# Norms of a gated layer moved into the layer before it, and its input scaling moved from VectorE to GpSimd

**Profiler page.** One profiled execution on the slowest core, in us unless ns is written; L12 is line 12 of the kernel. 1 busy time (PEld: TensorE's weight loads), 2 busy tenths in 40 slices (PEclk: granted clock), 3 DMA queues, 4 the chain that ended last, 5 costly groups with the idle time before them and its releaser, 6 DMA issues.

```text
span 1499.6 us, 31749 instructions
## 1 busy us (share of the span) xinstructions
PE 1372.1 (92%) x10706; PEld 1098.3 (73%) x10706; DVE 876.5 (58%) x1845; ACT 742.3 (49%) x2813; POOL 417.9 (28%) x566
## 2 busy tenths in 40 slices
PE   5867799999999689999989999989988999998899
PEld 4744455455545379999968888869977888887899
DVE  2545556665666775676455555566654555556664
ACT  1324554665566652222475655563336656657432
POOL 1114554565556410000032322230001322323000
PEclk9988998899989899999999999999999999999999
DMA  4203000000000020000100000002001000000000
GB/s 160 71 21 116 5 5 1 5 4 0 4 4 1 1 93 1 0 0 1 57 5 5 4 7 3 0 2 92 0 1 61 5 4 3 3 3 2 8 21 28
DMA packets 13494, 30.30 MB, mean 20 GB/s; under 512 B 2528, under 2 KB 9056, under 8 KB 12768
## 3 DMA queue, kind: packets, MB, share of 16 engines
q1 hardware_dynamic: 13408, 29.23, 5.5%
HBM read 27.13 MB, written 2.10 MB: 19 GB/s over the span
## 4 chain that ended last, share of the span: by engine, by line
PE 62%; issue 20%; POOL 8%; DVE 7%; ACT 2%; DMA 0%; SPq 0%; DVEq 0%; POOLq 0%; ACTq 0%
PE bank L885 54%; PE bank L898 8%; POOL p L1811 3%; POOL xT L1811 1%; POOL kbd L1811 1%; DVE nmax L1372 1%; DVE pT L1271 1%; DVE xn L1347 1%; DVE stats L1301 1%; POOL rstd L1774 1%; DVE xn L1351 1%; ACT p L1623 0%; DMA p<-in_media 0%; DVE kbd L1444 0%; POOL o L1811 0%
## 5 line engine op out<-in xcount | busy, mean ns | idle before, releaser
L1372 DVE TENSOR_REDUCE nmax<-bank 128x4 f32<-128x512 f32 x256 | 164.6, 684 | 108.0 <-PE bank L885 107.4
L1271 DVE COPY pT<-bank 128x512 f32<-128x512 f32 x256 | 164.4, 680 | 103.8 <-PE bank L898 103.7
L885 PE MATMUL bank<-w_ff_rounded,hT_rounded 128*128 128x256 f32 x944 | 218.1, 286 | 7.4 <-ACT w_ff_rounded L1737 2.6
L1623 ACT ACTIVATE p<-bank,nmax 128x128 f32<-128x128 f32 x512 | 180.0, 379 | 80.3 <-DVE nmax L1372 80.3
L1811 POOL TENSOR_TENSOR p<-p,rshare 128x512 f32<-128x512 f32 x128 | 132.2, 1054 | 281.9 <-DVE rshare L1379 281.6
L885 PE MATMUL bank<-xT_rounded,w_ff_rounded 128*128 128x256 f32 x864 | 196.2, 284 | 3.5 <-issue 2.4
L885 PE MATMUL bank<-xT_rounded,kbd_rounded 128*128 128x256 f32 x608 | 172.6, 284 | 0.0
L885 PE MATMUL bank<-xn_rounded,w_ff_rounded 128*128 128x256 f32 x608 | 172.0, 283 | 0.0
L885 PEld LDWEIGHTS bank<-w_ff_rounded,hT_rounded 128*128 128x128 f32 x944 | 163.5, 193 | 9.0 <-ACT v L1560 3.0
L885 PE MATMUL bank<-kbd,hT 64*128 64x128 f32 (+2 forms) x1280 | 150.8, 364 | 4.2 <-ACT p L1623 4.0
L885 PEld LDWEIGHTS bank<-xT_rounded,w_ff_rounded 128*128 128x128 f32 x864 | 148.7, 192 | 4.6 <-issue 3.1
(11 more groups left out here) (165 smaller groups left out, 2998.5 us busy)
## 6 DMA issues: line engine op xcount, KB each, us to landing
ctxT<-in_ctxT SPq DMA_DIRECT2D x32, 128.0 KB, 2.4
w_ff<-in_w1b SPq DMA_DIRECT2D x6, 640.0 KB, 6.5
w_att<-in_w2a SPq DMA_DIRECT2D x1, 3072.0 KB
w_att<-in_w3a SPq DMA_DIRECT2D x1, 3072.0 KB
w_att<-in_w1a SPq DMA_DIRECT2D x1, 2304.0 KB
hT<-in_xT SPq DMA_DIRECT2D x8, 256.0 KB, 3.1
o<-in_x SPq DMA_DIRECT2D x8, 256.0 KB, 2.9
w_ff<-in_w2b SPq DMA_DIRECT2D x1, 2048.0 KB, 7.6
```

The source lines that it names most:

```text
L885: return pe.matmul(dst, lhsT, rhs, start=first, stop=last)
L1271: dve.tensor_copy(dst, src).then_inc(sems[s[0], "copied"], 1)
L1372: dve.tensor_reduce(nmax[:, s[4], :], bank[:, :].rearrange("p (h t) -> p h t", h=QUAD), AX_X, ALU.max, negate=True).then_inc(sems[s[0], "m ...
L1623: t = act.activation(p[:, part], bank[:, part], ACT.Exp, bias=nmax[:, g, j:j + 1], accum_out=rsum[:, g, j:j + 1])
```

**Timings so far.**

| | us |
|---|---|
| median of 3 runs | 1501.8 (1501.39 to 1508.01) |
| the profiled execution | 1501.73, span 1499.6 |
| TensorE busy, 0 to 60 us / 60 to 120 us (memory layer) | 40.35 / 45.15 of 60 each |
| TensorE busy, 200 to 300 / 300 to 400 / 400 to 500 us (gated layer) | 93.70 / 93.64 / 93.15 of 100 each |
| GpSimd busy, 200 to 300 us | 54.65 of 100 |
| VectorE busy, 200 to 300 us | 61.11 of 100 |

**Task.**

```
# layer 0, memory
memory_proj = einsum('bme,de->bmd', memory, W_mem)
attn = softmax(einsum('bnd,bmd->bnm', x, memory_proj) / sqrt(D))
ctx  = einsum('bnm,bmd->bnd', attn, memory_proj)
gate = sigmoid(concat([x, ctx]) @ W_gate.T + b_gate)
x    = rmsnorm(x + gate * ctx, norm_w)
# layer 1, gated
h     = rmsnorm(x, ln_in_w)
mixed = where(vm, h @ v_qkv, h @ l_qkv)        # vm: per-token expert mask
q, k, v = split(mixed); q, k = rotary(q, k)     # 16 heads of 16
ctx = causal_attention(q, k, v)
x   = x + where(vm, ctx @ v_dense, ctx @ l_dense)
x   = x + cross_attention(rmsnorm(x) @ cq_w, encoder @ ckv_w) @ cdense_w
x   = x + where(vm, swiglu(rmsnorm(x); v_*), swiglu(rmsnorm(x); l_*))
# layers 2 and 3: attention on media tokens, then a feed-forward; both with layernorm
```

**Modification.** The statistics and the reciprocal root of the gated layer's input are made in the memory loop, right after a unit's output is written (`end`), and kept for all sequences in a new buffer `rstd_in`, multiplied with the mask. `scale_self` is now a step of GpSimd: one multiply over sequences, experts and columns, ahead of everything else in slot 0, and with it the copy of the mask into `vm_here`. The list of the transition is another: the first scaling stands at the head of the last memory iteration, the transposes behind the end of unit A, the first projection behind the half of unit B, and the rest behind its end. Some other side steps of the gated slots move by a slot or less.

```diff
@@ gated_sides
-        return [(ahead(("norm_self", u)), [], ahead(("scale_self", u))),
+        return [(ahead(("scale_self", u)), [], []),
                 ([], ahead(("xvT", u), ("xlT", u)), []),
                 ([], [], ahead(("qk", u, 0), ("qk", u, 1), ("qkT", u, 0)) + keys_a[:1]),
-                ([], of_v(("dense", v, 0)) + keys_a[1:], of_v(("dense", v, 1), ("norm_cross", v))),
-                ([], ahead(("v1", u)) + of_v(("scale_cross", v)) + ahead(("qkT", u, 1)) + keys_b, []),
-                ([], of_v(("nT", v), ("ck", v)), keys_c[:1]),
+                ([], keys_a[1:], of_v(("dense", v, 0), ("dense", v, 1), ("norm_cross", v))),
+                ([], ahead(("v1", u)) + of_v(("scale_cross", v)) + ahead(("qkT", u, 1)) + keys_b[:1] + of_v(("ck", v)), []),
+                ([], of_v(("nT", v)), keys_b[1:] + keys_c[:1]),
@@ steps_memory
-    of_a, end_a, end_b = half(A_, here(*pre_memory(B_)), []), here(("end", A_)), here(("end", B_))
-    if norms:
-        first = [s for slot in gated_body() for s in slot if s[1]]
-        n = first.index((("qkT", A_, 0), 1))
-        return of_a + end_a + half(B_, first[:n], []) + end_b + first[n:]
+    end_a, end_b = (here(("end", u), ("norm_self", u)) for u in range(UNITS))
+    of_a = half(A_, here(*pre_memory(B_)), [])
+    if pre[0] != ("memT", A_):
+        scaled, *turned = ahead(*pre[:3])
+        return ([scaled] + of_a + end_a + turned + half(B_, [], []) + ahead(pre[3]) + end_b + ahead(*pre[4:]))
     return of_a + half(B_, ahead(*pre), end_a) + end_b
@@ VectorE, norm
-                if s[0] == "norm_cross":
+                if s[0] == "norm_self":
+                    dve.wait_ge(*after(ph, it, ("end", u), "done"))
+                elif s[0] == "norm_cross":
@@ VectorE, scale
-                    dve.wait_ge(*after(ph, it, ("nT" if which == "self" else "nT2", u), "mm", back=1))
+                    dve.wait_ge(*after(ph, it, ("nT2", u), "mm", back=1))
...
-                    if which in ("self", "mlp"):
+                    if which == "mlp":
@@ GpSimd, to_rstd
-                if experts:
+                if s[0] == "norm_mlp":
                     pool.tensor_copy(vm_here[:, u, :, :], vm[:, rows(it, u), :])
...
-                    pool.tensor_tensor(rstd[:, u, :, :], ms[:, u, 3, :].unsqueeze(2).broadcast_to([P, ROWS, EXPERTS]),
-                                            vm_here[:, u, :, :], ALU.mult).then_inc(sems[s[0], "rstd"], 1)
+                    to, vm_u = ((rstd_in, vm) if s[0] == "norm_self" else (rstd, vm_here))
...
+                    pool.tensor_tensor(to, ms[:, u, 3, :].unsqueeze(2).broadcast_to([P, ROWS, EXPERTS]), vm_u, ALU.mult).then_inc(sems[s[0], "rstd"], 1)
+
+            def scale_self(ph, it, s, bank):
+
+                u = s[1]
+                pool.wait_ge(*after(PHASES[0], it, ("norm_self", u), "rstd"))
+                pool.wait_ge(*after(ph, it, ("dense", u, ROWS - 1), "added", back=1))
+                pool.tensor_copy(vm_here[:, u, :, :], vm[:, rows(it, u), :])
+                pool.wait_ge(*after(ph, it, ("nT", u), "mm", back=1))
+                to_all = [P, ROWS, EXPERTS, D]
+                pool.tensor_tensor(xn[u][:, :, :, :], x_all[:, rows(it, u), :].unsqueeze(2).broadcast_to(to_all),
+                                   rstd_in[:, rows(it, u), :].unsqueeze(3).broadcast_to(to_all), ALU.mult)\
+                    .then_inc(sems[s[0], "xn"], 1)
```

More of the change, by code:

```diff
@@ L235, in pre_self @@
 def pre_self(u):
-    return [s for slot in gated_body() for s, early in slot if early and s[0] not in ("norm_self", "scale_self")]
+    return [s for slot in gated_body() for s, early in slot if early]
 def spreads(kind, u):
@@ L280, in steps_self @@
     slots = gated_body()
-    if pre[0] == ("xvT", A_):
+    if pre[0] == ("scale_self", A_):
         return [s for slot in slots for s in slot]
@@ L334, in steps_ff2 @@
             + rest_b + ahead(*pre[second:]))
-PLAN = [(0, steps_memory, None, pre_memory), (1, steps_self, "self", pre_self),
+PLAN = [(0, steps_memory, None, pre_memory), (1, steps_self, "", pre_self),
         (1, steps_mlp1, "mlp", pre_mlp1), (2, steps_attn2, "ln", pre_attn2),
@@ L374, in __init__ @@
         self.layer, self.weave, norm, pre = PLAN[index]
-        self.norms = [(f"{kind}_{norm}", u) for u in range(UNITS) for kind in ("norm", "scale")] if norm else []
+        self.norms = [(f"{kind}_{norm}", u) for u in range(UNITS) for kind in ("norm", "scale") if norm]
         self.pre = pre(A_)
@@ L505 @@
     del PRIME[_k, "mm"]
-for _k, _e in (("cv", "mm"), ("v2", "mm"), ("mem", "mm"), ("gate0", "mm"), ("out0", "fused"), ("qk", "sum"), ("nT2", "mm"), ("nT", "mm"), ("mix", "mm"), ("mix_cross", "mm"), ("up1", "mm"), ("up1", "h"), ("oT2", "mm")):
+for _k, _e in (("cv", "mm"), ("v2", "mm"), ("mem", "mm"), ("gate0", "mm"), ("out0", "fused"), ("qk", "sum"), ("nT2", "mm"), ("nT", "mm"), ("mix", "mm"), ("mix_cross", "mm"), ("up1", "mm"), ("up1", "h"), ("oT2", "mm"), ("norm_self", "rstd"), ("dense", "added")):
     PRIME[_k, _e] = max(ph.of_kind.get(_k, 0) for ph in PHASES)
@@ L570, in build @@
         rstd = sb("rstd", [P, UNITS, ROWS, EXPERTS])
+        rstd_in = sb("rstd_in", [P, B, EXPERTS])
         vm_here = sb("vm_here", [P, UNITS, ROWS, EXPERTS])
@@ L1318, in out0 @@
                 dve.wait_ge(*after(ph, it, s, "fused"))
+                dve.wait_ge(*after(ph, it, ("norm_self", u), "rstd", back=1))
                 spread(ph, it, s, lambda b: w.fused[:, b, :])
@@ L1508, in _ @@
             stages = dict(mem=mem, score0=score0, mix0=mix0, gate0=gate0, out0=out0, norm_self=norm, norm_cross=norm,
-                          norm_mlp=norm, norm_ln=norm, scale_self=scale, scale_cross=scale,
+                          norm_mlp=norm, norm_ln=norm, scale_cross=scale,
                           scale_mlp=scale, scale_ln=scale, qk=qk, scores=scores, turn=turn, share=share,
@@ L1776, in to_rstd @@
                     pool.wait_ge(*after(ph, it, s, "pow"))
-                    pool.tensor_tensor(rstd[:, u, :, :], ms[:, u, 3, :].unsqueeze(2).broadcast_to([P, ROWS, EXPERTS]),
-                                            vm_here[:, u, :, :], ALU.mult).then_inc(sems[s[0], "rstd"], 1)
+                    to, vm_u = ((rstd_in, vm) if s[0] == "norm_self" else (rstd, vm_here))
+                    at = rows(it, u) if s[0] == "norm_self" else u
+                    to, vm_u = (t[:, at, :] if s[0] == "norm_self" else t[:, at, :, :] for t in (to, vm_u))
+                    pool.tensor_tensor(to, ms[:, u, 3, :].unsqueeze(2).broadcast_to([P, ROWS, EXPERTS]), vm_u, ALU.mult).then_inc(sems[s[0], "rstd"], 1)
[9 more added lines that the diff above has]
+                    .then_inc(sems[s[0], "xn"], 1)
             def qk(ph, it, s, bank):
@@ L1821, in _ @@
             stages = dict(share=share, share_cross=share, mrow=media_rows, spread_self=spread_self, spread_cross=spread_cross, out0=to_rstd, norm_self=to_rstd, norm_mlp=to_rstd,
-                          norm_cross=to_rstd, norm_ln=to_rstd, qk=qk)
+                          norm_cross=to_rstd, scale_self=scale_self, norm_ln=to_rstd, qk=qk)
             for (kind, event), n in PRIME.items():
```

**Predicted.** The prediction took TensorE to set the pace in the gated layer. Its terms, -12 (wait), -4 (transition) and +5 (memory loop), gave -11 us; with 2 us more for units outside the window, 1489 us, range 1479 to 1501.

**Effect.** The kernel now needs 2.8% less time.

| | before | after |
|---|---|---|
| median | 1502.03 us (4 runs) | 1460.69 us (4 runs) |
| ratio after to before | | 0.972, 95% interval 0.9693 to 0.9748 |
| span of the profiled execution | 1499.6 us | 1458.8 us |
| first score matmul of the gated layer starts | 122.5 us | 117.6 us |
| last score mask matmul of the gated layer starts | 475.8 us | 430.7 us |

The change is worth 41 us, about three times the 13 us that were forecast. The last two lines (the first and the last matmul that adds the causal mask) divide the 40.8 us by which the span shrank: 4.9 us before the first scores, 40.2 us between the first and the last (353.3 us against 313.1 us), and 4.3 us given back behind the last (1023.8 us against 1028.1 us).

The account below looks back on a forecast made before the run.

Parts of the forecast that it names:

- The wait: Gated layer, 180 to 470 us: of TensorE's 14.3 us waiting for the scaled input, about 12 us would go.
- GpSimd has room for the multiply: Gated layer: GpSimd, idle 59.4 us before these, takes one 128x1024 multiply, estimated at about 2.1 us.
- The price in the memory loop: Memory loop: statistics and aggregation on VectorE, 1.1 us per unit, seven new units, 8 us if all on the path; 5 counted.
- The transition: Last memory step: TensorE stood 8.15 us before the first transposes; the scaling moved to the iteration's head gains 4 us.
- The way to no gain: Memory loop pays 8 us, GpSimd's roots delay outputs as much again, its longer multiply holds up gated-loop shares: 1503 us.

**Why the prediction was wrong.**

The direction was right and the size was not: 13 us of gain were forecast, with 1479 to 1501 us, and 41 us came.

The main cause of the measured gain: in the gated layer TensorE waited some 2.4 us in every steady unit (two sequences, half an iteration) for the scaled input, and behind these waits its granted clock stood at half, 1.2 instead of 2.4 GHz, for up to 10 us of full work. The change cut the wait to 0.7 us, and the clock stayed at 1.00 from 200 to 400 us. A unit went from 50.1 to 44.0 us; from the first to the last scores the layer went from 353.3 to 313.1 us. Of these 40.2 us, 14.2 are less waiting and 26.0 are the same 2052 matmuls taking less time, at a clock of 0.99 instead of 0.92. When three small unread operations on GpSimd brought a wait of about 2.6 us back into the changed kernel, the time rose to 1497.5 us, against 1460.7; in that run the one unit whose clock did not fall took 45.9 us, and those whose clock fell 49.2 to 50.9 us. With one such operation TensorE waited 1.3 us, the clock stayed at 1.00, and the kernel took 1470.7 us. The other side steps that the change moves have no part in it: with them put back the kernel took 1460.6 us.

- **The wait: right.** The prediction counted 12 us of the 14.3 us of waiting between 180 and 470 us as saved. Over the whole gated stage the wait for the scaled input fell from 15.8 to 4.7 us, by 11.1 us.
- **The clock: the step that failed.** The sum priced a wait at its own length and put the clock at nothing. The profile before showed a granted clock of 0.90 to 0.95 where TensorE was 93% busy, and the prediction did not ask where the missing part lay. In stretches of 2 us it lies right behind each of the six waits between 180 and 470 us. The clock was worth 26 us in the layer, twice all that was forecast, and is the term that the sum lacked. The Trainium skill, "TensorE: Matmul & The Clock Gate", section "What's actually happening", gives the clock gate two states, a half and a full rate; the trace agrees, with 0.50 and 1.00 and values between them only where a stretch holds a change.
- **GpSimd has room for the multiply: right.** It was put at 2.1 us and took 1.90, and TensorE waits 0.7 us a unit for it. With the norms made early but the four multiplies kept on VectorE, behind two small copies, the kernel took 1485.1 us, since TensorE then waited 2.4 us a unit for VectorE's next copies. So the early norms alone do not give the gain; whether the multiplies without those small copies would have fitted on VectorE wasn't tried.
- **The price in the memory loop: too low.** 5 us were counted for the added statistics. The last iteration's first output came 7.0 us later, 95.14 to 102.18 us, and even 8.5 us later if counted from the loop's first output (56.7 us against 65.1 us). The six added norms ahead of it are 6.6 us of VectorE's time at 1.1 us each, so the price was at least the whole of it. Here too the clock was left out: in that stretch TensorE's three waits for the probabilities sum to 8.7 us instead of 3.5, and its granted clock is 0.87 instead of 0.93. No run took the norms out of the loop by themselves, so how the price divides stays open.
- **The transition: too low as well.** 4 us of gain were counted, of an 8.15 us wait of TensorE behind the memory layer's last output of unit A. From that output to the first scores of the gated layer the time fell by 12 us, from 27.3 to 15.4, so the memory loop's price and the transition together made 4.9 us of gain where 1 us of loss was forecast. What gains there is the new order: with the old order of the transition the changed kernel took 1483.48 us and its first scores began at 133.2 us, 10.7 us later than before the change, because GpSimd reached the ready scaling only behind another unit's norm.
- **The way to no gain** (a memory loop that pays double, and shares held up on GpSimd) did not come: the loop's price was paid, but it is about a fifth of what the gated layer gave.
- Some 4 us were given back behind the last scores of the gated layer, where the clock was low in both kernels; no run looked into that.

**What to carry to other kernels.**

A recurring wait of TensorE is to be priced with what the granted clock does behind it: cut the stretch around one wait into pieces of 2 us, read the clock, and add half of the time at half speed to the wait's own length. An average clock of 0.90 to 0.95 in a loop that is 93% busy was the sign here. And an operation whose inputs are ready is no earlier than its place in its engine's list: making the input early gave nothing at the transition until the step was also moved ahead.

**What the runs showed of the hardware.**

- Behind TensorE's waits of 2.2 to 2.9 us in the gated layer the clock fell in most units, and stayed at half for some 3 to 10 us while TensorE was busy all the time. It didn't fall behind a wait of 2.63 us at 231.34 us (the changed kernel with three small operations ahead of the scaling) and one of 2.45 us at 318.78 us (the scaling kept on VectorE). With one small operation ahead of the scaling, and waits for the scaled input of at most 1.6 us, it stayed at 1.00 from 200 to 400 us. The length of the wait alone does not decide it: while the changed kernel's gated layer was still filling, the clock fell behind a wait of 1.88 us that ended at 160.76 us.
- One multiply of 128x1024 on GpSimd took 1.90 us, less than two of 128x512 (1.04 us each).
- The same four 128x256 multiplies took VectorE 1.14 us while GpSimd stood still and 2.66 us beside two of GpSimd's 128x512 multiplies (281.40 us in the kernel before). The Trainium skill, "SBUF — State Buffer", section "Who interferes with whom", says that such a multiply by a scalar can enter a mode that takes the ports which both engines share, and that the one that comes second waits; the longer duration beside GpSimd agrees with it, but no run here separates the port from other causes.
